# Shift rows of the queries turned in a block's last chunk, and the last cross-attention block's mask additions all on VectorE

**Profiler page.** One profiled execution on the slowest core, in us unless ns is written; L12 is line 12 of the kernel. 1 busy time (PEld: TensorE's weight loads), 2 busy tenths in 40 slices (PEclk: granted clock), 3 DMA queues, 4 the chain that ended last, 5 costly groups with the idle time before them and its releaser, 6 DMA issues. The chain is left out here.

```text
span 2165.8 us, 29066 instructions
## 1 busy us (share of the span) xinstructions
PE 1758.4 (81%) x9640; PEld 834.5 (39%) x9640; DVE 1452.4 (67%) x3924; ACT 1135.1 (52%) x1434; POOL 823.9 (38%) x542
## 2 busy tenths in 40 slices
PE   5889878878878878888787578999999984399990
PEld 4556522222322232223222244433333333288880
DVE  5232389999899999999993768888888815011112
ACT  1221115878777877887888225666656670022220
POOL 3056143666566656665666441101010002400005
PEclk9999967999999999999998779999999995699995
DMA  5966144353322432242210142110100011155534
GB/s 158 107 223 243 49 128 119 84 169 106 87 78 70 114 86 70 72 115 75 78 31 1 51 139 60 42 37 19 33 20 10 1 46 56 43 204 200 183 135 117
DMA packets 138248, 197.99 MB, mean 91 GB/s; under 512 B 15266, under 2 KB 108842, under 8 KB 138111
## 3 DMA queue, kind: packets, MB, share of 16 engines
q1 hardware_dynamic: 133758, 185.21, 29.4%
q0 software_dynamic: 4352, 11.09, 1.7%
HBM read 157.73 MB, written 39.69 MB: 91 GB/s over the span
## 5 line engine op out<-in xcount | busy, mean ns | idle before, releaser
L592 PE MATMUL pT<-k_mem,qm_mem 115*128 115x400 bf16 (+5 forms) x1112 | 379.5, 356 | 94.8 <-DVE xnT L750 69.7
L617 PE MATMUL pS<-qm_mem,k_mem 115*128 115x512 bf16 (+2 forms) x1472 | 427.1, 370 | 3.2 <-ACT probsT_mem L695 1.1
L705 ACT ACTIVATE probsT_mem<-probsT_mem 128x1024 f32<-128x1024 f32 (+1 forms) x416 | 415.5, 1052 | 0.0
L750 DVE CUSTOM_DVE_ANT_0 pT<-pT,k_mem 128x400 f32<-128x400 f32 (+1 forms) x688 | 395.8, 606 | 21.7 <-PE pT L592 21.5
L632 PE MATMUL pV<-probsT_mem,v_aug 128*17 128x512 f32 (+4 forms) x2944 | 370.6, 575 | 13.6 <-ACT probsT_mem L705 12.2
L888 POOL TENSOR_TENSOR probsT_mem<-probsT_mem,x_mem 128x1024 f32<-128x1024 f32 x128 | 303.1, 2368 | 163.2 <-ACT probsT_mem L693 158.2
L695 ACT ACTIVATE probsT_mem<-pS 128x1024 f32<-128x1024 f32 (+3 forms) x320 | 273.2, 896 | 151.0 <-PE pS L617 80.5
L693 ACT ACTIVATE probsT_mem<-pS 128x1024 f32<-128x1024 f32 (+1 forms) x208 | 213.0, 1024 | 158.0 <-PE pS L617 157.7
L592 PEld LDWEIGHTS pT<-k_mem,qm_mem 115*128 115x128 bf16 x1112 | 101.8, 98 | 413.8 <-DVE xnT L750 230.3
L888 POOL TENSOR_TENSOR probsT_mem<-probsT_mem,xnT 128x1024 f32<-128x1024 f32 (+1 forms) x80 | 189.2, 2365 | 111.5 <-ACT probsT_mem L693 107.0
L592 PE MATMUL pM<-k_mem,qm_mem 115*128 115x400 bf16 (+4 forms) x552 | 197.2, 357 | 42.4 <-DVE xnT L750 33.8
(11 more groups left out here) (222 smaller groups left out, 2374.0 us busy)
## 6 DMA issues: line engine op xcount, KB each, us to landing
k_mem<-in_L_ffn_fc_w SPq DMA_DIRECT2D x32, 1024.0 KB, 8.2
k_mem<-mask SPq DMA_DIRECT2D x64, 400.5 KB, 3.2
k_mem<-mask SPq DMA_DIRECT2D x64, 400.0 KB, 3.2
k_mem<-in_mask_1x1xSxS_fk SPq DMA_DIRECT2D x16, 800.5 KB, 4.5
mask<-k_mem SPq DMA_DIRECT2D x16, 800.5 KB, 4.3
xnT<-mask SPq DMA_DIRECT2D x48, 256.0 KB, 3.5
qm_mem<-cq_parts SPq DMA_DIRECT2D x112, 64.0 KB, 2.9
k_mem<-fk_parts SPq DMA_DIRECT2D x112, 64.0 KB, 2.3
```

The source lines that it names most:

```text
L592: pe.matmul(y_bank(k)[:, 0:w], st.q[0:CROWS, n % 3, r, tq * P:(tq + 1) * P], st.keys[0:CROWS, GH * g + r, start:start + w], start=True, st ...
L617: mm = pe.matmul(pS[0:rows, r, 0:QB - off], st.keys[0:CROWS, GH * g + r, kt * P:kt * P + rows], st.q[0:CROWS, n % 3, r, off:QB], start=Tru ...
L705: act.activation(out, out, ACT.Exp, scale=-1.0).then_inc(st.probs, 1)
L750: dve.tensor_tensor_reduce(scores, scores, mask, 1.0, FAR, ALU.add, ALU.min, out)\
```

**Starting point.**

- median of three runs: 2166.99 us (2166.0 to 2168.79)
- profiled execution, its own time: 2167.46 us
- profiled execution, its span: 2165.8 us
- mean granted TensorE clock: 0.927
- busy over the span: PE / DVE / ACT / POOL: 1758.4 / 1452.4 / 1135.1 / 823.9 us
- 400 to 900 us (cross-attention): PE / DVE / ACT / POOL busy: 408.88 / 477.11 / 393.21 / 317.46 us of 500
- 1130 to 1175 us (end of cross-attention): PE / DVE / ACT / POOL busy: 32.34 / 20.50 / 44.95 / 36.66 us of 45
- 1300 to 1780 us (causal attention): PE / DVE / ACT / POOL busy: 454.68 / 370.87 / 309.88 / 47.69 us of 480

**Computes.**

```python
# cross-attention (the causal one: the same with a triangular mask)
qh = _split_heads(q @ Wq + bq); kh = _split_heads(k @ Wk + bk); vh = _split_heads(v @ Wv + bv)
logits = jnp.einsum('bhqd,bhkd->bhqk', qh, kh) / jnp.sqrt(jnp.asarray(DEPTH, dtype=jnp.float32))
logits = logits + mask * NEG_INF_SCALE
attn = jax.nn.softmax(logits, axis=-1)
out = jnp.einsum('bhqk,bhkd->bhqd', attn, vh)
out = out.transpose(0, 2, 1, 3).reshape(B, Sq, D_MODEL)
return out @ Wo + bo
```

**Patch.** The four shift steps of a block move from the chunk that lies three chunks (causal: two) ahead of the block, where they stood behind the second pair's scores and the values, into the last chunk ahead of it, where they stand before the second pair's scores. In the last cross-attention block the first pair of each chunk is no longer copied by ScalarE and added by GpSimd; VectorE adds the mask to both pairs from PSUM, and ScalarE exponentiates the pairs in the order 0, 1.

```diff
             def shifts_in(self, slot):
-                found = [m for m in range(1, len(BLOCKS)) if self.first[m] - self.lead == slot]
+                found = [m for m in range(1, len(BLOCKS)) if self.first[m] - 1 == slot]
                 return found[0] if found else None
...
             def by_pool(self, slot, pair):
-                return pair == 0
+                return pair == 0 and slot < self.first[-2]
...
-            def dve_count(self, slot):
-                return sum(not self.by_pool(s, 1) for s in range(slot + 1))
+            def dve_count(self, slot, pair):
+                return sum(not self.by_pool(s, p) for s in range(slot + 1) for p in range(2) if (s, p) <= (slot, pair))
...
                 yield from (("score", item) for item in self.quarter(slot, 1))
+                if self.shifts_in(slot) is not None:
+                    yield "shifts", self.shifts_in(slot)
                 yield "chunk", 1
                 yield from (("score", item) for item in self.quarter(slot, 2))
                 if slot >= self.lag:
                     yield "values", slot - self.lag
-                if self.shifts_in(slot) is not None:
-                    yield "shifts", self.shifts_in(slot)
                 yield from (("score", item) for item in self.quarter(slot, 3))
...
                     elif slot:
-                        pe.wait_ge(st.dve_added, st.dve_count(slot - 1))
+                        pe.wait_ge(st.dve_added, st.dve_count(slot - 1, what))
...
-                    for pair in (1, 0):
+                    for pair in (1, 0) if st.by_pool(what, 0) else (0, 1):
...
-                elif kind == "chunk" and what == 1 and st.masked and not st.by_pool(slot, 1):
+                elif kind == "chunk" and st.masked and not st.by_pool(slot, what):
...
-                    dve.wait_ge(st.scores, 2 * slot + 2)
-                    dve.tensor_tensor(st.probs_of[0:rows, slot % 4, 2:4, :], pS[0:rows, 2:4, :],
+                    pair = slice(2 * what, 2 * what + 2)
+                    dve.wait_ge(st.scores, 2 * slot + what + 1)
+                    dve.tensor_tensor(st.probs_of[0:rows, slot % 4, pair, :], pS[0:rows, pair, :],
                                       mask_turned(kt)[0:rows, :].unsqueeze(1).to_broadcast([rows, 2, QB]), ALU.add)\
                        .then_inc(st.dve_added, 1)
```

More of the change, by code:

```diff
@@ L678, in heads_act @@
                         last = st.first[NG * (what // KC) - 1] + kt
-                        act.wait_ge(st.dve_added, st.dve_count(last))
+                        act.wait_ge(st.dve_added, st.dve_count(last, 1))
                         act.wait_ge(st.pool_added, st.pool_count(last, 1))
@@ L703, in heads_act @@
                         else:
-                            act.wait_ge(st.dve_added, st.dve_count(what))
+                            act.wait_ge(st.dve_added, st.dve_count(what, pair))
                         act.activation(out, out, ACT.Exp, scale=-1.0).then_inc(st.probs, 1)
```

**Predicted.** VectorE was taken to set the pace through most of the cross-attention, busy 477 of 500 us. From 2167 us, +31 (shifts), -6 (last block) and -3 (causal) gave 2189; predicted 2188 us, range 2171 to 2202.

**Effect.** The edit cost 1.9% of the run time.

| | before | after |
|---|---|---|
| median | 2167.36 us (2166.0 to 2168.79) | 2208.38 us (2206.25 to 2210.2) |
| span of the profiled execution | 2165.8 us | 2208.5 us |
| first to fifteenth output copy of the cross blocks (fourteen blocks) | 739.21 us | 782.98 us |
| VectorE busy / idle in that stretch | 697.14 / 42.1 us | 700.83 / 82.2 us |
| fifteenth to sixteenth output copy (the last cross block) | 35.32 us | 29.19 us |

The ratio of after to before is 1.0189, 95% interval 1.0171 to 1.0206: the kernel became slower by 41 us. The output copy is ScalarE's copy of a block's result out of pV, one for each block; it serves here as a mark of the stages. All of the loss, and somewhat more, came between the first and the fifteenth output copy. There VectorE does the same work as before, but stands idle for 40 us more.

The account below looks back on a forecast made before the run.

Parts of the forecast that it names:

- The shifts hold TensorE, and VectorE starves behind it: Last chunk of cross-attention blocks: TensorE held at the fourth shift until ScalarE's first copy ends; VectorE idle 3.3 us, not 1.0.
- The size of that term: Cross-attention: VectorE's added idle time, about 2.2 us in each of 14 blocks still taking later minima, +31 us.
- The last block, 6 us less: Last cross-attention block: without ScalarE's copy a chunk takes about 2.45, not 2.80 us; 4.5 plus some 1.5 us gained.
- The causal attention, 3 us less: Causal attention: the wait for GpSimd's split goes, but VectorE still waits for four copies; perhaps -3 us.
- The way to the other side: Both stages: ScalarE reaches shift copies before VectorE drains its banks, old 1 us idle goes; about 2140 us; faster 0.13.

**Why the prediction was right on the direction and wrong on the size.**

The kernel became slower by 41.0 us, from 2167.36 to 2208.38 us. The main cause is that the shifts, placed ahead of the second pair's scores, hold TensorE: the fourth shift needs a bank that ScalarE empties only after two exponentials, and VectorE, which sets the pace of the cross-attention, gets no work meanwhile. With ScalarE's copies taken ahead of the exponentials, and the order of every other engine left alone, the time was 2157.87 us: the whole loss came back. The move of the shifts cost 48.9 us, of which 19.4 us hung on the fall of TensorE's granted clock that came with the hold; the mask additions gave 7.4 us.

- **The shifts hold TensorE, and VectorE starves behind it: right.** The forecast was that VectorE would be idle for 3.3 us ahead of its addition in a last chunk; the trace shows 3.45 us, with TensorE waiting 1.94 us for ScalarE's first copy. The Trainium skill (TensorE: Matmul & The Clock Gate, section "Architectural detail: the array is 16× 32×32, not 1× 128×128") says that ScalarE's queue is strictly first in, first out, and the trace agrees: the copy of a shift that is ready at 1075.38 starts at 1077.65, right after the exponentials.
- **The size of that term, 2.2 us in each of 14 blocks, 31 us in all: wrong, and this is the step that failed.** The move of the shifts cost 48.9 us: 2208.38 with it, 2159.47 us with the mask additions alone. The forecast priced everything behind the hold at the speed that it had before. But in 11 of 14 blocks the granted clock fell from 1.00 to 0.50 around the end of the hold, from the 2.4 to the 1.2 GHz level. The eight matmuls of the values then took up to 1.91 us, and VectorE waited a second time, 0.4 to 0.9 us in ten of the 11 blocks; in the three blocks in which the clock stayed at 1.00 the values took 1.05 us and there was no second wait. With matmuls put into the wait, so that TensorE stayed at work, the clock stayed at 1.00 in all 14 blocks and 2188.96 us were measured: 19.4 of the 48.9 us hung on the clock. The 29.5 us left are close to the 31 us forecast for the hold, and with the clock kept up VectorE's wait at the shifts was 3.44 to 3.9 us in the 14 blocks, against 0.98 to 1.87 us before the change: 2.3 us more in the mean. The Trainium skill (the same page, section "HAM oscillation — how this bites in real kernels") describes a kernel in which each wait for a DMA, longer than the hold here, leaves the next burst of matmuls at the lower clock; the trace agrees in part, with 0.50 around 11 of the 14 holds of 1.9 us and 1.00 throughout the other three.
- **The last block, 6 us less: right.** With the mask additions alone, and the shifts where they were, the kernel took 7.4 us less, 6.3 us of it in the last block (28.98 in place of 35.32 us). A chunk took 2.34 us, where 2.45 had been forecast in place of 2.80. About 0.9 us of the gain came by a way that the forecast did not count on: the last eight matmuls of the values took 1.91 us at a granted clock of 0.50 before, and 1.05 us at 1.00 after.
- **The causal attention, 3 us less because TensorE no longer waits for GpSimd's split: not seen.** From the last cross output copy to the last causal one the changed kernel took 597.36 us, the kernel before 596.78 us. With ScalarE's cross-attention order alone changed it was 592.97 us for the same causal code, so differences of this size can't be read from one trace. The idle time of TensorE's matmuls ahead of the causal shifts that GpSimd's split ended did shrink as said, from 5.4 to 0.8 us in sum; what VectorE ended there grew from 1.9 to 5.8 us, and the stage's time did not follow.
- **The way to the other side, that ScalarE might reach the copies before VectorE had drained its banks: did not happen in the changed kernel.** It also would not have given 2140 us. With the copies taken ahead of the exponentials ScalarE reached the first one just before VectorE's last minimum ended (1088.21 and 1088.30 us), and VectorE still waited 1.56 us or more at each set of shifts; its idle time between the first and the fifteenth output copy was 43.0 us, about as before the change (42.1 us), and the time 2157.87 us.
- **Whether the last chunk as such is a bad place is only partly answered.** With the shifts in the last chunk but behind the values the kernel took 2176.17 us, 16.7 us more than with the old chunk and 32.2 us less than after the change. With ScalarE's copies first the same last chunk cost nothing in the whole time (2157.87 against 2159.47 us, intervals that overlap). So the chunk alone does not decide it; what stands ahead of the shifts and of their copies does for the most part. No run has the shifts in the old chunk but ahead of the second pair's scores.

**What to carry to other kernels.**

Before work is moved that needs more buffers than there are, look at what stands in the queue of the engine that empties them: a step of four through three banks waits for whatever that engine has ahead of its first copy, here 1.99 us of exponentials, and everything behind the step on the issuing engine waits too. When a change makes TensorE stand still where it did not before, price the work behind the stop also at the lower clock, since here two fifths of the loss (19.4 of 48.9 us) were that. Of the two cures tried here, taking the emptying engine's copies first is the better one, since it removes the hold: it gave back 50.5 us, and filling the wait with matmuls, which leaves the hold, 19.4 us.

**What the runs showed of the hardware that was not expected.**

- Around a hold of 1.9 us on TensorE the granted clock fell to 0.50 in 11 of the 14 blocks, for about 3 us in eight of them and for over 6 us in three. The fall did not always wait for TensorE to have work again: in four blocks it came 0.5 to 0.9 us before the end of the hold, in seven 0.1 to 1.3 us after it. In the block whose shifts are copied from 396.46 us on, the clock was already at 0.50 while TensorE still stood:

```profile
396.46:397.11 0.65, 0.01 (x1) 0.01 (x2) 0.00 (x0) 0.65 (x2) 0.56 (x1) 0.50 0.00 0
```

- In the other 3 of the 14 blocks, with the same hold of 1.94 us and the same 3.45 us of VectorE's idle time, the clock stayed at 1.00; no run shows what makes the difference.
- Eight matmuls of 512 columns with unused results, 1.90 us put into each hold, kept the granted clock at 1.00 in all 14 blocks and did not lengthen VectorE's wait: it was 3.45 us in most blocks, as it was without them where the clock stayed at 1.00.
- VectorE's additions of 128x1024 from PSUM ran without a gap at 1.17 us each (11.72 us for ten), where a single one is listed with 1.22 to 1.23 us.
